# Relation products of a four-layer GNN in fp32 instead of six bf16 part products, with 5 and 6 picked slots instead of 4

## What was changed

The sided row (fp32) is transposed and multiplied in fp32, in one pass over the fp32 matrices, where six bf16 part products were summed. The part splits on DVE and ACT (two casts, two subtractions a pair) and their semaphores are gone. The number of picked slots goes from 4 to 5 in layer three and to 6 in layer four (of 23), worked in groups of two (the fifth alone), and as many fewer are gathered. The relation matrices of layer three are stored to DRAM in fp32 and loaded from there in two transfers, those of layer four come straight from the input. On PE the selection matmuls of the next group no longer come slot by slot between the multiplies, but all ahead of them; the two output areas are used in turn.

```diff
-    ALL_PICKS = [8, 8, 4, 4]
+    ALL_PICKS = [8, 8, 5, 6]
...
+    rel2_raw = dram("relation_matrices", [D, R2 * D])
...
-        rel_w = {2: attr_mem[:, 0:3 * WIDE_W[2] // 2].bitcast(bf16).rearrange("p (k n) -> p k n", k=3),
-                 3: attr_mem[:, 3 * WIDE_W[2] // 2:3 * (WIDE_W[2] + WIDE_W[3]) // 2].bitcast(bf16)
-                 .rearrange("p (k n) -> p k n", k=3)}
+        rel_w = {2: attr_mem[:, 0:WIDE_W[2]], 3: attr_mem[:, WIDE_W[2]:WIDE_W[2] + WIDE_W[3]]}
...
-        picked_T = sb("picked_T", [P, 2, 3, P], bf16)
+        picked_T = sb("picked_T", [P, 2, P])
...
+        def rel_out(layer, b, i):
+            odd = (b * ALL_PICKS[layer] + i) % 2
             if layer == 2:
-                return psA[:, 0:2 * BANK] if s else psB[:, 2 * BANK:4 * BANK]
-            return psB[:, (2 + s) * BANK:(3 + s) * BANK]
+                return psA[:, 0:2 * BANK] if odd else psB[:, 2 * BANK:4 * BANK]
+            return psB[:, (2 + odd) * BANK:(3 + odd) * BANK]
+
+        def together(layer, q):
+            return min(2, ALL_PICKS[layer] - 2 * q)
...
             act.dma_start(rel2_sb[D:P, :], rel2_sb[0:D, :]).then_inc(s_rel2, 16)
+            act.dma_start(rel2_raw, rel2_sb[0:D, :]).then_inc(s_rraw, 16)
...
-                def split_rows(trip, b, q):
-                    pair = rel_pairs(layer, trip, b) + q + 1
-                    act.wait_ge(s_sided, pair)
-                    nc.scalar.copy(side_parts[0], sided).then_inc(s_high, 1)
-                    act.wait_ge(s_rrest, pair)
-                    nc.scalar.copy(side_parts[1], sided_rest).then_inc(s_mid, 1)
-                    act.wait_ge(s_rturn, pair)
-                    nc.scalar.copy(picked_T[:, :, :, :], rel_turned).then_inc(s_rcop, 1)
+                def copy_turned(trip, b, q):
+                    n = together(layer, q)
+                    act.wait_ge(s_rturn, rel_pairs(layer, trip, b) + q + 1)
+                    nc.scalar.copy(picked_T[:, 0:n, :], rel_turned[:, 0:n, :]).then_inc(s_rcop, 1)
...
             def turn_rel(layer, trip, b, q):
-                pair = rel_pairs(layer, trip, b) + q
-                pe.wait_ge(s_low, pair + 1)
-                pe.wait_ge(s_mid, pair + 1)
-                for s in range(2):
-                    for k in range(3):
-                        last = nc.tensor.transpose(rel_turned[:, s, k, :], side_parts[k][:, s, :], ident_b[:, :])
+                pe.wait_ge(s_sided, rel_pairs(layer, trip, b) + q + 1)
+                for s in range(together(layer, q)):
+                    last = nc.tensor.transpose(rel_turned[:, s, :], sided[:, s, :], ident[:, :])
                 last.then_inc(s_rturn, 1)
 
-            def multiply_rel(layer, trip, b, q, s):
-                slot = rel_slots(layer, trip, b) + 2 * q + s
-                if s == 0:
-                    pe.wait_ge(s_rcop, rel_pairs(layer, trip, b) + q + 1)
-                if some(slot - 1):
-                    pe.wait_ge(s_put, slot - 1)
-                terms = ((0, 0), (0, 1), (0, 2), (1, 0), (1, 1), (2, 0))
-                for n, (part, w) in enumerate(terms):
+            def multiply_rel(layer, trip, b, q):
+                pe.wait_ge(s_rcop, rel_pairs(layer, trip, b) + q + 1)
+                for s in range(together(layer, q)):
+                    slot = rel_slots(layer, trip, b) + 2 * q + s
+                    if some(slot - 1):
+                        pe.wait_ge(s_put, slot - 1)
                     for col in range(0, WIDE_W[layer], BANK):
-                        last = nc.tensor.matmul(rel_out(layer, s)[:, col:col + BANK], picked_T[:, s, part, :],
-                                                rel_w[layer][:, w, col:col + BANK],
-                                                start=(n == 0), stop=(n == len(terms) - 1), skip_group_check=True)
-                last.then_inc(s_prod, 1)
+                        last = nc.tensor.matmul(rel_out(layer, b, 2 * q + s)[:, col:col + BANK], picked_T[:, s, :],
+                                                rel_w[layer][:, col:col + BANK], start=True, stop=True)
+                    last.then_inc(s_prod, 1)
...
                 for q in range(PLACES[layer]):
                     turn_rel(layer, *nxt, q)
                     ahead = (*nxt, q + 1) if q + 1 < PLACES[layer] else (*after, 0) if after else None
-                    for s in range(2):
-                        if ahead:
-                            pick_rel(layer, *ahead, s)
-                        multiply_rel(layer, *nxt, q, s)
+                    if ahead:
+                        pick_rel(layer, *ahead)
+                    multiply_rel(layer, *nxt, q)
...
-            def split_rel(layer, trip, b, q, meanwhile):
+            def side_rel(layer, trip, b, q):
...
                     ALU.mult).then_inc(s_sided, 1)
-                v.wait_ge(s_high, done)
-                nc.vector.tensor_tensor(sided_rest, sided, side_parts[0], ALU.subtract).then_inc(s_rrest, 1)
-                meanwhile()
-                v.wait_ge(s_mid, done)
-                nc.vector.tensor_tensor(side_parts[2], sided_rest, side_parts[1], ALU.subtract).then_inc(s_low, 1)
```

More of the change, by code:

```diff
@@ L152, in gnn_stack @@
         bit_values = {n: sb(f"bit_values{n}", [P, len(rel_bits_of[n])], i32) for n in (2, 3)}
-        rel_bits = [sb(f"rel_bits{b}", [P, 4, 7], i32) for b in range(2)]
-        rel_side = [sb(f"rel_side{b}", [P, 4, 2]) for b in range(2)]
-        picked_T = sb("picked_T", [P, 2, 3, P], bf16)
+        rel_bits = [sb(f"rel_bits{b}", [P, 6, 7], i32) for b in range(2)]
+        rel_side = [sb(f"rel_side{b}", [P, 6, 2]) for b in range(2)]
+        picked_T = sb("picked_T", [P, 2, P])
         ident_h = sb("ident_h", [P, P], fp16)
@@ L191, in gnn_stack @@
         tb = sb("tb", [P, GW])
-        sided_rest = tb[:, 0:4 * D].rearrange("p (s n) -> p s n", s=2)
-        side_parts = [part_hm[:, 0:2, :], part_hm[:, 2:4, :], part_hl[:, 0:2, :]]
         pair_deg = ta[:, 0:2 * HC].rearrange("p (h s) -> p h s", s=2)
@@ L239, in gnn_stack @@
         rel_fold = psA[:, 2 * BANK:3 * BANK].rearrange("p (s h f) -> p s h f", s=2, f=D)
-        rel_turned = psA[:, 3 * BANK:3 * BANK + 3 * P].bitcast(bf16).rearrange("p (s k e) -> p s k e", s=2, k=3)
-        def rel_out(layer, s):
+        rel_turned = psA[:, 3 * BANK:3 * BANK + 2 * P].rearrange("p (s e) -> p s e", s=2)
+        def rel_out(layer, b, i):
+            odd = (b * ALL_PICKS[layer] + i) % 2
             if layer == 2:
-                return psA[:, 0:2 * BANK] if s else psB[:, 2 * BANK:4 * BANK]
-            return psB[:, (2 + s) * BANK:(3 + s) * BANK]
+                return psA[:, 0:2 * BANK] if odd else psB[:, 2 * BANK:4 * BANK]
+            return psB[:, (2 + odd) * BANK:(3 + odd) * BANK]
+        def together(layer, q):
+            return min(2, ALL_PICKS[layer] - 2 * q)
         hist = psA[:, 3 * BANK:3 * BANK + 2 * HC]
@@ L314, in gnn_stack @@
         s_sided = sem("rel_rows_sided")
[L315 to L320, removed]
+        s_rturn = sem("rel_sides_transposed")
+        s_rcop = sem("rel_sides_copied")
+        s_rraw = sem("relations_stored")
         s_prod = sem("rel_products_made")
@@ L482, in load_sides @@
                 sp.wait_ge(s_aps, 2 * PAIRS)
-                for n, (w, R) in ((2, (rel2, R2)), (3, (rel3, R3))):
-                    for k in range(3):
[L485 to L488, removed]
+                sp.wait_ge(s_rraw, 16)
+                for side in range(2):
+                    rows = slice(side * HALF, (side + 1) * HALF)
+                    sp.dma_start(rel_w[2][rows, :].rearrange("i (r o) -> i r o", o=D),
+                                 rel2_raw[:, :].rearrange("i (r s o) -> i r s o", s=2, o=D)[:, :, side, :])\
+                        .then_inc(s_relw, 16)
+                    sp.dma_start(rel_w[3][rows, :].rearrange("i (r o) -> i r o", o=D),
+                                 W3.rearrange("(r s) i o -> i r s o", s=2)[:, :, side, :]).then_inc(s_relw, 16)
             for layer in range(4):
@@ L630, in chunks @@
                     act.wait_ge(s_wparts, 1)
+                    act.wait_ge(s_rraw, 16)
                     act.wait_ge(s_pool, 7)
@@ L636, in chunks @@
                         .then_inc(s_ramp, 1)
-                def split_rows(trip, b, q):
-                    pair = rel_pairs(layer, trip, b) + q + 1
-                    act.wait_ge(s_sided, pair)
-                    nc.scalar.copy(side_parts[0], sided).then_inc(s_high, 1)
-                    act.wait_ge(s_rrest, pair)
-                    nc.scalar.copy(side_parts[1], sided_rest).then_inc(s_mid, 1)
-                    act.wait_ge(s_rturn, pair)
-                    nc.scalar.copy(picked_T[:, :, :, :], rel_turned).then_inc(s_rcop, 1)
+                def copy_turned(trip, b, q):
+                    n = together(layer, q)
+                    act.wait_ge(s_rturn, rel_pairs(layer, trip, b) + q + 1)
+                    nc.scalar.copy(picked_T[:, 0:n, :], rel_turned[:, 0:n, :]).then_inc(s_rcop, 1)
```

(94 more changed lines are left out.)

## The program it belongs to

```python
x = _layernorm(x + _L0_gnn_ref(x, src, dst, edge_weight, W, b))
x = _layernorm(x + _L1_gnn_ref(x, edge_index, edge_attr_64, W, b, eps))
# layer three: 32 relations, rel_weight = einsum('rb,bio->rio', coeff, basis)
for r in range(32):
    msg = x[src] @ rel_weight[r] * (edge_type_32 == r)[:, None]
    out = out.at[dst].add(msg)
x = _layernorm(x + out / in_degree[:, None] + x @ self_weight + bias)
# layer four: 16 relations
msg = einsum('nd,rdo->nro', x, weight)[src, edge_type_16] * norm
x = _layernorm(x + relu(segment_sum(msg, dst)))
```

## Where the time went without the edit

| what | us |
|---|---|
| time, median of three (3406.08 to 3406.74) | 3406.32 |
| the profiled execution's own time | 3404.32 |
| its span in the profile | 3402.5 |
| PE busy (share) | 2632.7 (77%) |
| DVE busy | 2166.1 (64%) |
| ACT busy | 850.9 (25%) |
| POOL busy | 2382.4 (70%) |
| chunks of layer three, about | 1640 to 2440 |
| chunks of layer four, about | 2560 to 3350 |

### Its profile

How to read it: one execution, slowest core, us unless ns; L and a number is a source line. 1 busy time by engine, 2 the same in 40 slices (tenths; PEclk the granted TensorE clock), 3 DMA queues, 4 the chain that set the end, 5 groups by cost and what they waited for, 6 DMA issues and landing times. The chain is left out here.

```text
span 3402.5 us, 62425 instructions
## 1 busy us (share of the span) xinstructions
PE 2632.7 (77%) x22393; PEld 2033.5 (60%) x22538; DVE 2166.1 (64%) x4009; ACT 850.9 (25%) x1573; POOL 2382.4 (70%) x2467
## 2 busy tenths in 40 slices
PE   5499999996698999979788888888665766667672
PEld 4388888885587888864455555555434544445451
DVE  8767777775566666644466666666455666666664
ACT  0011111111223222226233333333242222222221
POOL 4577777775777777761677777777637777777775
PEclk9999999996799999989899999999788888888885
DMA  2122222221344444436222222222242222222221
GB/s 53 36 62 61 70 61 70 61 67 46 80 115 106 106 110 102 114 91 286 71 53 61 61 53 62 53 62 53 58 168 53 62 53 62 60 54 62 53 62 45
DMA packets 136748, 256.73 MB, mean 75 GB/s; under 512 B 68693, under 2 KB 68693, under 8 KB 133397
## 3 DMA queue, kind: packets, MB, share of 16 engines
q1 hardware_dynamic: 55590, 174.28, 14.4%
q0 software_dynamic: 77952, 79.98, 12.4%
q10 hardware_dynamic: 3149, 1.71, 0.3%
HBM read 109.83 MB, written 144.26 MB: 75 GB/s over the span
## 5 line engine op out<-in xcount | busy, mean ns | idle before, releaser
L560 POOL DMA_INDIRECT got<-table,idx x2336 | 2234.0, 956 | 868.6 <-issue 705.5
L934 PE MATMUL psA<-hist_mem,ytiles 128*128 128x256 bf16 (+1 forms) x5544 | 651.9, 278 | 10.9 <-DVE ytiles L1332 10.9
L841 PE MATMUL psB<-hist_mem,ytiles 128*128 128x256 bf16 (+1 forms) x5544 | 558.6, 263 | 71.0 <-ACT got L663 70.6
L841 PE MATMUL psB<-parts,ytiles 128*128 128x256 bf16 (+1 forms) x5544 | 558.1, 263 | 46.7 <-ACT got L663 35.5
L934 PEld LDWEIGHTS psA<-hist_mem,ytiles 128*128 128x128 bf16 x5544 | 519.0, 105 | 120.3 <-DVE ytiles L1332 11.2
L841 PEld LDWEIGHTS psB<-hist_mem,ytiles 128*128 128x128 bf16 x5544 | 487.1, 98 | 135.6 <-issue 56.4
L841 PEld LDWEIGHTS psB<-parts,ytiles 128*128 128x128 bf16 x5544 | 486.8, 98 | 110.9 <-issue 38.4
L1276 DVE TENSOR_TENSOR_SCAN msgT<-psB,msgT 128x368 f32<-128x368 f32 x544 | 471.2, 909 | 4.7
L960 PE MATMUL psB<-attr_mem,picked_T 128*128 128x512 bf16 x1452 | 349.3, 382 | 42.6 <-ACT got L652 37.1
L948 PE MATMUL psA<-ident_b,part_hm 128*128 128x128 bf16 x528 | 68.7, 244 | 355.8 <-DVE part_hl L1366 355.8
L948 PEld LDWEIGHTS psA<-ident_b,part_hm 128*128 128x128 bf16 x528 | 39.4, 106 | 400.1 <-DVE part_hl L1366 400.1
(11 more groups left out here) (207 smaller groups left out, 2741.1 us busy)
## 6 DMA issues: line engine op xcount, KB each, us to landing
running_sums<-run SPq DMA_DIRECT2D x136, 736.0 KB
got<-table,idx POOLq DMA_INDIRECT x2336
table<-ytiles SPq DMA_DIRECT2D x25, 1024.0 KB, 3.8
attr_mem<-in_edge_attr_dram SPq DMA_DIRECT2D x68, 368.0 KB
table<-ytiles SPq DMA_DIRECT2D x25, 512.0 KB, 2.6
ends_sum<-running_sums,end_i POOLq DMA_INDIRECT x100, 2.5
table<-side SPq DMA_DIRECT2D x5, 160.0 KB, 2.7
table<-feats SPq DMA_DIRECT2D x5, 160.0 KB, 2.2
```

What stands on the lines that cost most here:

```text
L560: nc.gpsimd.indirect_dma_start(out=got[b][:, s * D:(s + 1) * D], out_offset=None, in_=tables[layer], in_offset=bass.IndirectOffsetOnAxis(a ...
L841: last = nc.tensor.matmul(folded(j)[:, i, 0:w, :], hot_pair(j)[:, i, c, :], table_parts[layer][:, FOLD * c:FOLD * c + w, k * D:(k + 1) * D ...
L934: last = nc.tensor.matmul(rel_fold[:, s, 0:w, :], hot_pair(q)[:, s, c, :], table_parts[layer][:, FOLD * c:FOLD * c + w, k * D:(k + 1) * D] ...
```

## A guess before measuring

GpSimd's gathers, 1.25 us each, were taken to set the pace of layers three and four, with TensorE and VectorE just above them in layer three. Gains of 28 and 72 us summed to 100 less: 3308 us, range 3280 to 3350.

## Timing with the edit

Change in run time: -3.8%.

The changed kernel takes 3276.5 us against 3406.5 us; the ratio of the times is 0.9616, with a 95% interval of 0.9603 to 0.9629. Both times are medians of four executions; one of the four of the changed kernel, at 9812.4 us, is a slow one that nothing here explains, and the ratio goes by the other three, 3273.7 to 3277.7 us.

A forecast was written before the change was run, and what follows sets the result against it.

The forecast's parts named there:

- layer three's loop at 22.9 us: Layer three: TensorE and VectorE wait for each other at a chunk's end, 22.9 us, just above GpSimd's gathers; 28 us gained.
- TensorE's work: Per chunk of layer three some 21.2 us (5 x 2.2 selecting, 5 x 1.7 multiplying, 1.5 turning and replicating); layer four 20 us.
- a slot's selection, 2.2 us: TensorE in layers three and four: selecting one picked slot was put at 2.2 us, five of them in a layer-three chunk.
- the turning and replicating: TensorE in a chunk of layer three: turning and replicating were put at 1.5 us together.
- Layer four's loss of 0.3 us a chunk: Layer four: the period stays near the gathers' 21.3 us a chunk, with 0.3 us lost, so 72 us are gained.
- An fp32 product over 512 columns: TensorE's multiply: an estimated 0.87 us at full clock, against 1.3 to 1.46 us for six part products.
- fp32 matmuls twice as long: Slower case: layer three becomes TensorE's at 27 us a chunk, losing 107 us against 72 gained, 3441 us; slower 0.07.
- the 72 us set against it: Layer four's forecast gain, set against the 107 us that layer three would lose in the slower case.
- The price of a gather: GpSimd in layers three and four: 1.25 us for each gather with its issue, 124 us for all those taken away.
- VectorE's work: Layers three and four: two subtractions a pair fewer, but a slot and a group, or two slots, more: 17.5 us a chunk.
- The way to the slower side: Falling TensorE clock or doubled fp32 matmul time: layer three at 27 us a chunk, 3441 us in all; slower 0.07.

## Review

### Why the prediction was right in its direction and low in its size

**The main cause.** In layers three and four GpSimd issues one gather after another without a pause, 1.25 us each, and that was the pace before and is the pace after. The change takes 33 x 1 gathers from layer three and 33 x 2 from layer four. At the 1.248 us of a gather after, this is 41 + 82 = 124 of the 131 us gained between the first and last messages of the two layers. That the gathers are the pace, as the prediction said, is shown from both sides: with five more left out of every chunk the kernel fell further, to 3224.0 us (one execution), and with the fp32 products and the new order but the old four picks it stayed at 3402.6 us (3410.7 for the kernel before beside it).

**What makes it possible.** Fewer gathers alone are worth nothing: with five and six picked slots, and the bf16 part products and the order of the work left as before, the kernel took 3870.1 us. The chunk's second limit is the loop of TensorE and VectorE, and two parts of the change both shorten it. Times a chunk with five and six picks, layer three and layer four:

| | selections between multiplies | selections ahead of multiplies |
|---|---|---|
| six bf16 products and splits | 31.2 and 30.1 us (3870.1) | 26.8 and 25.6 us (3566.0) |
| one fp32 product, no splits | 23.6 and 22.8 us (3365.6) | 22.47 and 21.22 us (3276.5) |

Only the last reaches the gathers' 22.5 and 21.2 us; its own loop, seen with gathers left out, takes 21.8 and 20.3. The share of each part depends on whether the other is there, so none is given; and what the fp32 product gives and what the missing splits give was not measured apart.

**The step that missed: layer three's loop at 22.9 us.** The prediction held that TensorE and VectorE, waiting for each other at the end of a chunk, would be just slower than the gathers in layer three, so that only 28 of 41 us would come. With gathers left out, so that they no longer set the pace, the loop takes 21.76 us, and the layer gained 44.2. The term mis-sized was TensorE's work. Of the 22.9 us, 21.2 were put down as TensorE's work, which leaves 1.7 of waiting. With the gathers left out TensorE is busy 20.1 of the 21.76 us: the waiting is 1.7 as forecast, and the work is 1.1 less. Most of that is in the price of a slot's selection, 2.2 us, from a row with 21 matmuls in 2.22 us; but that is from the first start to the last end. The next group starts 2.05 us after it (at 3054.21 and 3056.26 us in the timeline of before), since a matmul's end overlaps the next one's start. Five slots cost 10.3 us and not 11, and the turning and replicating about 1.1 and not 1.5 (a turn of two slots takes 0.27 us to the next start). With 5 x 1.72 us for the products this makes some 19.9 us where 21.2 were put in.

**Layer four's loss of 0.3 us a chunk** was put in without a working; TensorE's work there was put at 20 us beside 21.3 of gathers. With the gathers left out that work is 18.8 us and the loop 20.3, and nothing was lost: 86.7 us gained where 72 were forecast.

**The gathers got shorter, which the prediction did not have.** The two subtractions of the part split have two SBUF inputs, and gathers that start in the midst of one took 0.97 to 1.18 us where others take 0.94. In the changed kernel none is that long. It is worth 3.0 us in layer three and 4.3 in layer four here, and 3.0 and 4.4 us in the kernel with the fp32 products and the new order but four picks.

**What was right by luck.** An fp32 product over 512 columns was estimated at 0.87 us at full clock, from a 64-column fp32 matmul of 0.22 us taken to be at the lower clock. It takes 0.86 (1.72 us from one slot's two products to the next slot's). The clock was guessed rightly, but the 0.22 us are those of a record, and an fp32 matmul stands as two. These are the 25 matmuls that follow layer one, in the timeline of before, and the window around them with the granted clock of 0.50:

```profile
803.90 10.91 PE L987 MATMUL psB<-tail_sum,carry_hot 128*128 128x64 f32 x50
```

```profile
803.00:816.00 13.00, 11.78 (x54) 11.59 (x54) 2.26 (x12) 1.38 (x2) 6.84 (x8) 0.50 0.09 17
```

One of them took 0.44 us, and the prediction's own working then gives 1.75 us for 512 columns at full clock, twice what they take. The 64-column matmul costs more a column than the wide one, and the two errors cancelled. Read rightly, the row would have made the prediction's "fp32 matmuls twice as long" its forecast. That case was priced too low as well: by the prediction's own terms it makes some 29.7 us a chunk of layer three (21.2 and 5 x 1.7 more), not 27, and 25.2 of layer four (20 and 6 x 0.87 more), above the 23.85 of before, so that the 72 us set against it would not have come.

**What held.** The price of a gather held, and VectorE's work: 17.4 and 17.3 us a chunk where 17.5 were put in. The way to the slower side, a clock that falls or fp32 matmuls twice as long, did not come: the granted clock was 1.00 in both layers. The cost of making the room, the selection order's part above all, the prediction did not name at all; it had the new order's loop in its sum without saying that the old order's would have been above the gathers.

**The sum.** Forecast were 28 + 72 = 100 us (98 in the last line, 3308). 13 more came because layer three's loop did not limit, 10 more because layer four's did not, and 7 from the shorter gathers: 130, where 131 were measured between the messages. 4 us were lost outside the chunks of the two layers: 3.2 of them before the first message of layer three. Some 1.9 of these lie in the chunks of layer one, which the change leaves alone and whose 33 periods take from 632 to 636 us in the traces of the seven kernels; what makes the rest no run here shows. That gives 127 us, the difference of the two profiled spans; the medians of the executions differ by 130.

### What to carry to other kernels

When one engine issues at a fixed price without a pause, count its instructions first; then ask of every other engine only whether its loop stays below that, with the distance between *starts* of like groups, not the busy time of one, as the price of pipelined matmuls. Where two engines hand work to each other, put on each one first what the other waits for: here the move of the next group's selections ahead of the multiplies was worth 89 us at equal work (3365.6 to 3276.5). Count matmuls in the code and not only records in the trace before a price is taken from a row. Busy time freed on an engine beside the pace gives next to nothing by itself (8 us here, from the shorter gathers), but can buy work that is taken from the pace.

### What the runs showed of the hardware

- Two fp32 matmuls over 512 columns took 1.72 us from start to next start at full granted clock (0.86 us each); the twelve bf16 ones that they replace took 2.75 us from the first start to the last end. One fp32 matmul stands as two records in the trace: 1056 for the 528 products of the changed kernel. One over 64 columns took 0.44 us at a granted clock of 0.50.
- The 48 long gathers of 639 by indirect DMA started 0.06 to 0.26 us into one of VectorE's two subtractions with two SBUF inputs and lasted 0.97 to 1.18 us, not 0.94; those under way before it were not touched.
- In layer four, with TensorE waiting up to 8.7 us, the granted clock was 0.80, and 42 matmuls behind such a wait took 6.71 us, not 4.27; with waits up to 4.9 us it was 0.86, and with none above 1.4 us 1.00.
